# A fused graph-attention layer: scores taken relative to a bound from the first step, features scaled as they are projected, and 11 of 16 projection steps issued among the first aggregations

### What does this kernel compute?

```python
# x: (8192, 128) fp32; adj: (8192, 8192) fp32 of 0 and 1, diagonal 1; W: (128, 128); a: (256,)
Wh = x @ W
e_src, e_dst = Wh @ a[:128], Wh @ a[128:]
e = leaky_relu(e_src[:, None] + e_dst[None, :], 0.2)
e = where((adj > 0) | eye, e, -9e15)
h = softmax(e, axis=1) @ Wh
out = layernorm(x + h)          # over the last axis, eps 1e-5
```

### What was edited?

The bound: `tmax` is now the maximum over the first projection step's scores alone, and a margin of 8 is added to it (`top`). The last steps' scores from x are gone, on GpSimd and VectorE both. The factors `q` and `v` are worked out step by step on ScalarE (`scores`), and the multiplication by `v` is done in `take_projection`, which VectorE does anyway; the GpSimd multiplications are gone. Each step's scores are first copied out by a small operation of VectorE (`keep_scores`). The check for a wide span of scores uses both ends of the scores and `top`.

The order: five projection steps stand ahead of the first aggregation; of the other eleven, TensorE does one behind every second tile of the first group, tiles 1 to 21, and VectorE takes them in between its numerators. The loads of x and of `adj` are interleaved, the first two steps' x is loaded in smaller pieces, and the mask of the first eight half slots is made in halves.

```diff
-    DS = D + 2
+    DS = D
...
-    FIRST = RT // WB
-    VC = 4
-    EARLY = 48
-    ES = EARLY // K
-    PRODUCTS = NX - ES
-    HELD = 15
+    FIRST = 5
+    SPREAD = 2
+    MARGIN = 8.0
+    HALVES = 4
...
+        wh_steps = [t.rearrange("p b (w c) -> p (b w) c", w=WB) for t in (proj[:, 2:4, :], turned[:, :, :])]
         wh_ps = [t.rearrange("p (w c) -> p w c", w=WB)[:, :, 0:D + 1]
                  for t in (proj[:, 2, :], proj[:, 3, :], turned[:, 0, :], turned[:, 1, :])]
         WH = len(wh_ps)
-        wa_ps = acc[0][:, 0:D]
...
+        def load_x(queue, t, b):
+            queue.dma_start(x_sb[quadrant(b), t, :, :].rearrange("p k d -> p (k d)"),
+                            x_rows[t // H, t % H, b]).then_inc(x_in[t], 16)
+        def load_x_pair(queue, u, b, landed):
             queue.dma_start(x_sb[quadrant(b), 2 * u:2 * u + 2, :, :].rearrange("p h k d -> p h (k d)"),
                             x_pairs[2 * u // H, 2 * u % H // 2, b]).then_inc(landed, 16)
         def wait_x(engine, t):
-            engine.wait_ge(x_in[t // 2], 16 * (Q - 1))
-            engine.wait_ge(x_pool_in[t // 2], 16)
+            if t < 2:
+                engine.wait_ge(x_in[t], 16 * Q)
+            else:
+                engine.wait_ge(x_pair_in[t // 2], 16 * 2)
+                engine.wait_ge(x_pool_in[t // 2], 16 * 2)
...
-            for u in range(NX // 2):
-                for b in range(2):
-                    load_x(nc.sync, u, b, x_in[u])
-            for k in range(UNITS):
-                for b in range(2):
-                    load_adj_unit(nc.sync, k, b)
+            for t in range(2):
+                for b in range(Q):
+                    load_x(nc.sync, t, b)
+            for b in range(2):
+                load_adj_half(nc.sync, 0, b)
+            for b in range(2):
+                load_x_pair(nc.sync, 1, b, x_pair_in[1])
+            for b in range(2):
+                load_adj_half(nc.sync, 1, b)
+            for b in range(2):
+                load_x_pair(nc.sync, 2, b, x_pair_in[2])
...
+                if s < AR:
+                    for b in range(2):
+                        load_x_pair(nc.sync, s + 2, b, x_pair_in[s + 2])
+                    if s == AR - 1:
+                        for u in range(AR + 2, NX // 2):
+                            for b in range(2):
+                                load_x_pair(nc.sync, u, b, x_pair_in[u])
...
-            pool.wait_ge(wa_row_ready, 1)
-            for k in range(PRODUCTS):
-                wait_x(pool, ES + k)
-                nc.gpsimd.tensor_tensor(products[k], x_sb[:, ES + k, :, :],
-                                        wa_row[:, :].unsqueeze(1).broadcast_to([P, K, D]),
-                                        ALU.mult).then_inc(products_ready, 1)
-            pool.wait_ge(ones_ready, 1)
-            pool.wait_ge(v_ready, 1)
-            for k in range(0, RT, VC):
-                if k == EARLY:
-                    pool.wait_ge(ones_ready, 2)
-                piece = whv[:, k:k + VC, 0:D]
-                nc.gpsimd.tensor_tensor(piece, piece, v[:, k:k + VC].unsqueeze(2).broadcast_to([P, VC, D]),
-                                        ALU.mult).then_inc(whv_ready, 1)
+            for u in range(3, NX // 2):
+                pool.wait_ge(xt_ready, 2 * u - 4)
+                for b in range(2, Q):
+                    load_x_pair(nc.gpsimd, u, b, x_pool_in[u])
...
+            def mask_half(w):
+                m, l = w // LU, w % LU
+                if m == 0:
+                    act.wait_ge(adj_half_in[l], 16 * Q)
+                else:
+                    act.wait_ge(adj_in[m % AR], 16 * Q)
+                if m >= MB:
+                    act.wait_ge(mask_t_ready, (m - MB + 1) * LU)
+                bits = adj_sb[:, m % AR, :, l * P:(l + 1) * P].bitcast(i32)
+                words = mask_sb[:, m % MB, l, :].rearrange("p (m w) -> p m w", w=P)
                 nc.scalar.activation(words, bits, ACT.Relu, scale=MASK_SCALE
-                                     ).then_inc(mask_half_ready if half == 0 else mask_ready, 1)
+                                     ).then_inc(mask_half_ready if l == 0 else mask_ready, 1)
...
+            def scores(t):
+                act.wait_ge(scores_ready, t + 1)
+                act.wait_ge(shift_ready, 1)
+                tiles = slice(t * K, (t + 1) * K)
+                nc.scalar.activation(whv[:, tiles, FD], st[:, 0, tiles], ACT.Exp, bias=shift2[:, :],
+                                     scale=SLOPE).then_inc(v_ready, 1)
+                nc.scalar.activation(q[:, tiles], st[:, 0, tiles], ACT.Exp, bias=shift8[:, :],
+                                     scale=1.0 - SLOPE).then_inc(q_ready, 1)
+            copy_x(0)
+            copy_x(1)
+            copy_x(2)
             for b in range(2, Q):
-                load_adj_unit(nc.scalar, 0, b)
-            for t in range(HELD - 1):
-                copy_x(t)
-                if t == 6 or t == 7:
-                    load_next(1, range(t - 4, t - 3))
-                elif t == 11:
-                    mask_half(0)
-                elif t == 12:
-                    load_next(2)
-            act.wait_ge(shift_ready, 1)
-            nc.scalar.activation(v[:, :], st[:, 0, :], ACT.Exp, bias=shift2[:, :], scale=SLOPE).then_inc(v_ready, 1)
-            nc.scalar.activation(q[:, :], st[:, 0, :], ACT.Exp, bias=shift8[:, :],
-                                 scale=1.0 - SLOPE).then_inc(q_ready, 1)
+                load_adj_half(nc.scalar, 1, b)
+            scores(0)
+            load_next(1)
+            copy_x(3)
             act.wait_ge(row_ready, 1)
             nc.scalar.activation(rho[:, 0, :], rho[:, 0, :], ACT.Exp, scale=-(1.0 - SLOPE)).then_inc(rho_first, 1)
-            copy_x(HELD - 1)
+            mask_half(0)
+            scores(1)
+            copy_x(4)
+            scores(2)
+            load_next(2)
+            copy_x(5)
+            scores(3)
             mask_half(1)
-            mask(1)
-            load_next(3)
-            for t in range(HELD, NX):
-                copy_x(t)
-            load_next(4)
+            scores(4)
+            for t in range(FIRST, NX):
+                k = t - FIRST
+                if k % 2 == 0 and k // 2 + LU < HALVES * LU:
+                    mask_half(k // 2 + LU)
+                if t + 1 < NX:
+                    copy_x(t + 1)
+                scores(t)
+                if k in (3, 5, 7, 9):
+                    load_next(3 + (k - 3) // 2)
...
-            dve.wait_ge(wa_psum, 1)
-            nc.vector.tensor_copy(wa_row[:, :], wa_ps).then_inc(wa_row_ready, 1)
+            def keep_scores(t):
+                dve.wait_ge(wh_psum, t + 1)
+                nc.vector.tensor_copy(st[:, :, t * K:(t + 1) * K].rearrange("p c k -> p k c"),
+                                      wh_steps[t % 2][:, :, FD:FD + 2]).then_inc(scores_ready, 1)
             def take_projection(t):
-                for k in range(t * (K // WB), (t + 1) * (K // WB)):
-                    dve.wait_ge(wh_psum, k + 1)
-                    nc.vector.tensor_copy(whv[:, k * WB:(k + 1) * WB, 0:D + 1], wh_ps[k % WH]).then_inc(wh_taken, 1)
-            def sum_products(k):
-                dve.wait_ge(products_ready, k + 1)
-                nc.vector.tensor_reduce(st[:, 0, EARLY + k * K:EARLY + (k + 1) * K], products[k], AX.X,
-                                        ALU.add).then_inc(t_late_ready, 1)
-            for t in range(ES):
-                take_projection(t)
-                if ES - 1 - PRODUCTS <= t < ES - 1:
-                    sum_products(t - (ES - 1 - PRODUCTS))
-            dve.wait_ge(wh_taken, EARLY // WB)
-            nc.vector.tensor_copy(st[:, 0, 0:EARLY], whv[:, 0:EARLY, FD]).then_inc(st_ready, 1)
-            dve.wait_ge(st_ready, 1)
-            dve.wait_ge(t_late_ready, PRODUCTS)
-            nc.vector.reduce_max(tmax_p[:, :], st[:, 0, :], AX.X).then_inc(tmaxp_ready, 1)
-            nc.vector.memset(whv[:, 0:EARLY, FD:D], 1.0).then_inc(ones_ready, 1)
+                tiles = slice(t * K, (t + 1) * K)
+                dve.wait_ge(v_ready, t + 1)
+                nc.vector.tensor_tensor(whv[:, tiles, 0:FD], wh_steps[t % 2][:, :, 0:FD],
+                                        whv[:, tiles, FD:D].broadcast_to([P, K, FD]), ALU.mult).then_inc(wh_taken, 1)
+            keep_scores(0)
+            dve.wait_ge(scores_ready, 1)
+            nc.vector.reduce_max(tmax_p[:, :], st[:, 0, 0:K], AX.X).then_inc(tmaxp_ready, 1)
             dve.wait_ge(tmax_spread, 1)
             nc.vector.reduce_max(tmax[:, :], tmax_ps, AX.X).then_inc(tmax_ready, 1)
             dve.wait_ge(tmax_ready, 1)
-            nc.vector.tensor_scalar(shift8[:, :], tmax[:, :], -(1.0 - SLOPE), None, ALU.mult)
-            nc.vector.tensor_scalar(shift2[:, :], tmax[:, :], -SLOPE, None, ALU.mult).then_inc(shift_ready, 1)
+            nc.vector.tensor_scalar(shift2[:, :], tmax[:, :], MARGIN, -SLOPE, ALU.add, ALU.mult)
```

(157 more changed lines are left out.)

55 lines of the change are left out of this document (16 added, 39 removed).

### What did one profiled run look like?

How to read it: one execution, slowest core, us unless ns; L and a number is a source line. 1 busy time by engine, 2 the same in 40 slices (tenths; PEclk the granted TensorE clock), 3 DMA queues, 4 the chain that set the end, 5 groups by cost and what they waited for, 6 DMA issues and landing times.

```text
span 949.4 us, 8409 instructions
## 1 busy us (share of the span) xinstructions
PE 927.5 (98%) x2516; PEld 455.0 (48%) x2516; DVE 911.7 (96%) x1626; ACT 509.4 (54%) x246; POOL 70.8 (7%) x111
## 2 busy tenths in 40 slices
PE   8799999999999999999999999999999999999996
PEld 7434444444444444444444444444444444444785
DVE  4899999999999999999999999999999999999994
ACT  3665466463737556374664646465463746546340
POOL 4630000000000000000000000000010000000000
PEclk9899999999999999999999999999999999999998
DMA  9999999999999999999999999999999999999800
GB/s 265 312 347 349 343 271 345 268 352 302 312 346 277 347 263 352 293 310 347 260 346 267 346 308 305 342 268 346 266 346 304 302 347 261 346 271 337 269 12 15
DMA packets 276516, 281.63 MB, mean 297 GB/s; under 512 B 10080, under 2 KB 272736, under 8 KB 276464
## 3 DMA queue, kind: packets, MB, share of 16 engines
q1 hardware_dynamic: 136736, 136.53, 50.2%
q10 hardware_dynamic: 136192, 135.55, 49.6%
q0 software_dynamic: 3536, 8.95, 2.8%
HBM read 276.76 MB, written 4.23 MB: 296 GB/s over the span
## 4 chain that ended last, share of the span: by engine, by line
PE 93%; DVE 3%; DMA 2%; SPq 1%; issue 1%; ACT 0%; ACTq 0%; DVEq 0%
PE acc L917 85%; PE acc L926 3%; PE proj L926 3%; DMA adj_sb<-in_adj_dram 2%; DVE pt L666 2%; PE turned L943 2%; SPq L288 1%; DVE mask_t L639 0%; DVE whv L589 0%; ACTq L300 0%; DVE y L687 0%; PE proj L876 0%; DVE mask_t L645 0%; DVE stats L695 0%; SPq L305 0%
## 5 line engine op out<-in xcount | busy, mean ns | idle before, releaser
L917 PE MATMUL acc<-pt,whv 128*128 128x512 f32 x1920 | 832.1, 595 | 4.9 <-DVE pt L666 4.7
L666 DVE SCALAR_TENSOR_TENSOR pt<-rho,q,mask_t 128x512 f32<-128x512 f32 x1024 | 705.9, 741 | 7.7 <-PE acc L917 6.6
L917 PEld LDWEIGHTS acc<-pt,whv 128*128 128x128 f32 x1920 | 364.6, 191 | 460.0 <-issue 373.5
L442 ACT ACTIVATE mask_sb<-adj_sb 128x4096 uint8<-128x4096 int32 x127 | 455.9, 3610 | 161.1 <-DVE mask_t L639 118.7
L639 DVE STREAM_TRANSPOSE mask_t<-mask_sb 128x512 uint32<-128x512 uint32 x256 | 179.3, 701 | 0.0
L500 ACT ACTIVATE std<-mv,eps_sb 128x4 f32<-128x4 f32 (+1 forms) x17 | 5.1, 297 | 187.4 <-DVE mv L701 187.4
L406 POOL DMA_DIRECT2D out_dram<-o_sb x60 | 29.6, 499 | 526.6 <-ACT o_sb L508 526.4
L926 PE MATMUL proj<-pt,whv 128*128 128x256 f32 x128 | 37.1, 380 | 0.0
L926 PE MATMUL acc<-pt,whv 128*128 128x256 f32 x128 | 36.9, 379 | 0.0
L508 ACT ACTIVATE o_sb<-y,shift,rstd 128x128 f32<-128x128 f32 x61 | 25.2, 483 | 21.0 <-DVE shift L711 21.0
L399 POOL DMA_DIRECT2D rho<-rho_dram x15 | 8.6, 572 | 272.8 <-DVE pt L666 267.8
(11 more groups left out here) (80 smaller groups left out, 119.8 us busy)
## 6 DMA issues: line engine op xcount, KB each, us to landing
adj_sb<-in_adj_dram ACTq DMA_DIRECT2D x256, 512.0 KB, 13.9
adj_sb<-in_adj_dram SPq DMA_DIRECT2D x256, 512.0 KB, 13.1
rho<-rho_dram POOLq DMA_DIRECT2D x15, 256.0 KB, 6.3
out_dram<-o_sb POOLq DMA_DIRECT2D x60, 64.0 KB, 5.3
x_sb<-in_x_dram SPq DMA_DIRECT2D x16, 128.0 KB, 11.2
x_sb<-in_x_dram ACTq DMA_DIRECT2D x8, 128.0 KB, 9.3
x_sb<-in_x_dram POOLq DMA_DIRECT2D x8, 128.0 KB, 8.5
out_dram<-o_sb SPq DMA_DIRECT2D x6, 32.0 KB, 1.9
```

What stands on the lines that cost most here:

```text
L442: nc.scalar.activation(words, bits, ACT.Relu, scale=MASK_SCALE).then_inc(mask_ready, 1)
L666: nc.vector.scalar_tensor_tensor(out=pt[:, n % PR, :], in0=rho[:, g % 2, :], scalar=q[:, t:t + 1], in1=mask_bytes[w % MT][:, :, k], op0=AL ...
L917: nc.tensor.matmul(acc[g % 2][:, :], whv[:, t, 0:D], pt[:, n % PR, :], start=t == 0, stop=t == RT - 1).then_inc(pt_used, 1)
```

### How fast was the old version?

| | before |
|---|---|
| time, median of 3 runs | 951.7 us (951.58 to 952.12) |
| time of the profiled execution | 951.23 us |
| span in its profile | 949.4 us |
| TensorE matmul busy | 927.5 us (98%) |
| VectorE busy | 911.7 us (96%) |
| ScalarE busy | 509.4 us (54%) |
| GpSimd busy | 70.8 us (7%) |
| aggregating matmuls in the chain that ended last | 85% + 3% + 3% |
| HBM traffic over the span | 296 GB/s |

### What was expected?

VectorE bounds the first group, TensorE all behind it: 54.3 + 14 + 4 + 2 = 74 us from 18.5 us puts tile 66 at about 93 instead of 102, 9 us gained; 942.5 us, 8 in 10 between 937.5 and 947.5.

### What happened to the run time?

Change in run time: +1.4%.

The changed kernel takes 965.5 us (964.49 to 966.91) against 951.7 us: 13.8 us more, a ratio of 1.0145, 95% interval 1.0128 to 1.0163. Its profiled execution took 964.81 us, with a span of 962.9 us against 949.4.

What follows compares the result with a forecast made beforehand.

Steps and rivals of the forecast that it cites:

- Tile 66: End of VectorE's first group: forecast at about 93 us instead of 102, a gain of 9 us.
- The start of the first numerators: Ahead of the first group: near 18.5 us, without eleven projection steps (14.6 us) and waits for the maximum (3 us).
- the terms without the waits: VectorE in the first group: 54.3 us for 67 tiles, 14 for takes and score copies, 2 for diagonal and small operations.
- A take: VectorE in the first group: one operation per projection step, about 0.8 us, some 14 steps.
- a copy of scores: VectorE in the first group: a small copy per projection step, put at 0.2 us.
- a numerator with GpSimd idle: VectorE: 0.67 us instead of 1.18 once the GpSimd multiplications go; 14 of them had lost 7 us.
- The waits between VectorE and TensorE: First group, every second tile: VectorE waits for TensorE's projection behind the aggregation, lead about two tiles; 4 us added.
- The pace of a pair of tiles with its step: Coupled stretch of the first group: 1.6 + 1.3 = 2.9 us, 3.3 with the added wait.
- A gain that nothing behind takes back: Behind tile 66: the 9 us gain stays to the end, as TensorE stays busy.
- The way to a slower kernel that the forecast named: Coupled stretch: TensorE's clock stays at 0.50, eleven pairs cost 27 us more, about 969 us; slower at all 0.07.

### Why was the prediction wrong?

The forecast was 942.5 us, 9 us faster; the kernel takes 965.5, 13.8 us slower. The main cause of the measured outcome is that adj reaches the first group too late. With the loads of slots 1 to 11 taken out of both kernels (a slot is the 2 MB of adj for eight tiles), the changed one is 4.0 us slower than the one before (962.5 against 958.6 us) instead of 13.8. About 10 of the 13.8 us are the supply, the loads together with their issue; the other 4 go with the order of VectorE and TensorE, as that difference vanished (958.1 us) when, without these loads, VectorE took the projections four tiles later. The forecast had no term for the loads at all.

The chain that leads there, as the profiles show it: the half masks of slots 1 to 3 are made one in every second projection step, so the last of them starts at 73.56 us, where the kernel before had the mask of slot 3 at 48.71. A buffer of adj is free for the next load only when its mask is made, and there are four. So SyncE, which loads one half of each slot, waited 34.5 us for three masks. ScalarE issued its half of slots 3 and 4 between its other work, at 51.93 and 58.68 us, the second 25 us after its buffer was free (the mask of slot 0 ended at 33.58). So for most of the time from 46 to 82 us one queue was loading alone, at 205 to 208 GB/s where two together gave 348. Between 36 and 85 us the loads run at 241 GB/s instead of 348, and 5.2 MB are missing. They are not made up soon: a group's aggregations take 54.94 us for eight slots of 2.1 MB, so they use 305 GB/s, and the loads give 348 at best. The Trainium skill, "DMA: Bandwidth & Descriptors", section "Specifications", puts the limit of HBM for one core at about 358 GB/s; the best long stretch here, 348 over 49 us, lies just below it and agrees. The mask of slot 11 starts at 116.67 us instead of 100.08. The copy of the first sums stands behind it in ScalarE's order, and 1.80 us more behind the issue of the next loads.

How the missing loads divide between the ring of four buffers and ScalarE's late issue is not shown. With half of the loads of slots 3 to 7 issued by GpSimd as soon as a buffer was free, and the half masks moved behind the copies of x, the time stayed (966.5 us). But GpSimd's loads then held up an earlier slot, whose first half mask started at 59.85 us instead of 51.43.

Point by point:

- Tile 66, the point that the forecast added up to, came at 113.4 us and not at about 93: 9.0 us from a later start, 11.6 from a longer stretch behind it. The start of the first numerators, forecast at 18.5 us, was 27.5. The forecast took the steps out of the sum and left the loads out. TensorE waits for the x of the second and third step until 12.3 and 16.1 us and, as it works in order, comes to the product of the first step and to the spread of its maximum only then. With all steps projecting the x of the first step and the other x loaded later, the first numerators came at 21.5 us; the other 3 us were not taken apart.
- VectorE's work was sized well: the terms without the waits came to 70 us, and it was busy 67.4 us in the 85.9 (the stretch less 18.4 of idle time and 0.1). A take took 0.68 us, forecast 0.8; a copy of scores 0.17, forecast 0.2; a numerator with GpSimd idle 0.74 instead of 1.18.
- The waits between VectorE and TensorE, forecast at 4 us, are the term that failed most: 18.4 us. The pace of a pair of tiles with its step came out as forecast, 3.37 us (51.80 to 55.17) against 3.3, but in part by luck: the step took VectorE 0.85 us and not 1.3, and VectorE was idle 9.3 of the 32 us from 45 to 77. The other half of the idle time, 9.1 us, came ahead of that, mostly from one stall: ScalarE waited 4.98 us for the second slot of adj, with the copy of x for step 6 behind it, and both other engines stood. Moving the half masks behind that copy brought tile 66 4.3 us sooner. With slots 1 to 11 not loaded 12.1 us of idle time were left, three times the forecast.
- "A gain that nothing behind takes back": the stretch from the turning of the first sums on is alike in both kernels, as forecast (840 us against 839.6), but the step failed by itself ahead of it. The copy of the sums stands behind the mask of a slot of adj, and what two kernels gained at tile 66 on the changed one was lost there. With the half masks moved, TensorE waited 4.5 us for the copy instead of 2.4 and the time was 964.8 us; with the takes four tiles later, the loads in place, 6.5 us and 967.3.
- The way to a slower kernel that the forecast named, TensorE at a granted clock of 0.50 through the coupled tiles, did not happen, though its 969 us are near. From 40 to 44 us the granted clock was 0.52, behind that stall, and from 50 to 80 it was 1.00.
- The bound from the first step and the multiplication in the take did not slow VectorE down: with all 16 steps ahead of the numerators again, tile 66 came at 99.5 us, 2.5 us sooner than before. That kernel too lost its gain to the wait for the copy (3.9 us) and ended at 955.4 us, against 951.0 for the kernel before beside it.

What stays open: how the time would come out with the supply mended and not cut, that is with masks made and both halves of each slot issued as early as before, among the projections; no kernel did that.

### What carries over to other kernels?

When work is moved so that a stage starts earlier, ask what feeds the stage and what frees the feed's buffers: here the loads followed the masks and ScalarE's order, both followed the projections, and a first group that started 8.5 us sooner was short of 5.2 MB of loads. Where two walls stand at nearly the same time (here the pace of tiles and the copy behind a late load), taking away either shows nothing at the end; look at a point ahead of both, such as the time of one tile, and cut a whole supply in both kernels to see what is left.

### What did the runs show of the hardware?

- The DMA share does not tell that the loads run at their best: it was 1.12 from 45 to 77 us in the changed kernel at 218 GB/s, and 1.10 at 348 GB/s in the kernel before. GB/s has to be read beside it, and by queue: one queue loading alone moved 205 to 208 GB/s in the changed kernel and 202 in the kernel before (32 to 34 us), two together 348. Each of the two fills its own half of the partitions, so the runs do not tell whether the queue or the half sets the rate.
- Queues that load at once can get equal packets and not equal bytes: with GpSimd issuing loads beside SyncE and ScalarE, the three moved 172, 171 and 172 packets from 44 to 48 us, and 0.64, 0.18 and 0.18 MB.
- Issuing a load can hold ScalarE for long: two loads took 5.3 us to issue, and one batch of six 10.87 us, where an unhindered issue takes 0.59 us. Work that stands behind them in its order waits for it: the copy of the sums behind the six loads started 10.94 us after the mask ahead of them had ended.
